# A graph network of eight rounds: which engine issues the loads, when the sums are cleared, and how the transformer's denominators are turned

## What was changed

In the six SAGE rounds ScalarE issues the loads of `h_in`, each behind the copy of the transposed table; in the three rounds with tail "relu" it issues also the loads of `agg_in`, at the start of a unit, and SyncE issues nothing. The clearing stores move behind ScalarE's preparation and behind the first `ends_in` loads. In round 7 the denominators, equal in all partitions, are turned by a transpose of one partition, and one value for each row takes the place of four.

```diff
+    TABLES_BY_ACT = (SAGE,)
+    SUMS_BY_ACT = ("relu",)
 # SyncE
-                    if not isinstance(u, int) or u + 2 <= UNITS:
+                    if kind not in TABLES_BY_ACT and (not isinstance(u, int) or u + 2 <= UNITS):
                         load_h(u + 2)
...
+                if tail in SUMS_BY_ACT:
+                    continue
...
-                load_h(0)
-                load_h(1)
+                if kind not in TABLES_BY_ACT:
+                    load_h(0)
+                    load_h(1)
 # TensorE, rows_out
-                        last = pe.matmul(pe_bank[2 + q][:, k * HEADS:(k + 1) * HEADS], den[q][:, k * P:(k + 1) * P],
-                                         head_pick[:], start=True, stop=True, skip_group_check=True)
+                        if r == R_TR:
+                            last = pe.transpose(pe_bank[2 + q][:, k:k + 1], den[q][0:1, k * P:(k + 1) * P], ident[0:1, 0:1])
+                        else:
+                            last = pe.matmul(pe_bank[2 + q][:, k * HEADS:(k + 1) * HEADS], den[q][:, k * P:(k + 1) * P],
+                                             head_pick[:], start=True, stop=True, skip_group_check=True)
 # ScalarE
             act.wait_ge(filled, FILLS)
-            for t, first, p, j in [(t, *z) for t in range(2) for z in big_zero]:
-                act.dma_start(agg[t][...], zeros[0:p, 0:j * P]).then_inc(zeroed, 16)
...
+            act.wait_ge(ends_in, 32)
+            for t, first, p, j in [(t, *z) for t in range(2) for z in big_zero]:
+                act.dma_start(agg[t][...], zeros[0:p, 0:j * P]).then_inc(zeroed, 16)
             act.wait_ge(tables_done, 1)
...
-                def front(u, r=r):
+                def front(u, r=r, kind=kind):
...
+                    if kind in TABLES_BY_ACT and (not isinstance(u, int) or u + 1 <= UNITS):
+                        load_h(u + 1)
+
+                def load_h(u, r=r, h_of=h_of):
+                    for s in range(2):
+                        act.wait_ge(htp_ready[s], htp_ready.at(r, u))
+                        act.sem_inc(act_turn, 1)
+                        act.dma_start(flat(h_in[s], width(u, s)), group_dram(h_of, u, s)).then_inc(h_loaded[s], 16)
+
+                def load_sums(u, r=r):
+                    for s in range(2):
+                        act.wait_ge(sum_ready[s], sum_ready.at(r, u))
+                        act.sem_inc(act_turn, 1)
+                        act.dma_start(flat(agg_in[s], width(u, s)), group_dram(agg[order(r)], u, s)).then_inc(agg_loaded[s], 16)
+
+                def before_units(i, r=r, tail=tail):
+                    if tail in SUMS_BY_ACT:
+                        for q in range(2):
+                            act.wait_ge(scattered[q], scattered.at(r, i))
+                        act.sem_inc(act_turn, 1)
 
                 def unit(u, r=r, tail=tail, h_to=h_to):
                     ahead = not isinstance(u, int) or u + 1 <= UNITS
+                    if tail in SUMS_BY_ACT:
+                        load_sums(u)
                     if ahead and tail != "gat":
                         front(u + 1)
...
+                if kind in TABLES_BY_ACT:
+                    if r > 0:
+                        for s in range(2):
+                            act.wait_ge(stored[s], stored.at(r, 0))
+                    load_h(0)
...
-                schedule(act, r, {SAGE: sage_pair, GAT: gat_pair, TR: tr_pair}[kind], lambda i: None, unit)
+                schedule(act, r, {SAGE: sage_pair, GAT: gat_pair, TR: tr_pair}[kind], before_units, unit)
 # VectorE, divided_rows
+                    per_row = HEADS if r == R_GAT else 1
+                    n = CPB * per_row
...
-                    dve.tensor_tensor(y_rows[q][:].rearrange("p k (h d) -> p (k h) d", h=HEADS),
-                                      pe_bank[q][:].rearrange("p (n d) -> p n d", d=HDIM),
-                                      den_inv[q][:, 1].unsqueeze(2).to_broadcast([P, CPB * HEADS, HDIM]),
+                    dve.tensor_tensor(y_rows[q][:].rearrange("p k (h d) -> p (k h) d", h=per_row),
+                                      pe_bank[q][:].rearrange("p (n d) -> p n d", n=n),
+                                      den_inv[q][:, 1, 0:n].unsqueeze(2).to_broadcast([P, n, P // per_row]),
                                       ALU.mult).then_inc(y_ready[q], 1)
```

More of the change, by code:

```diff
@@ L286, in gnn_kernel @@
         pool_turn, sp_turn, dve_turn = sem("pool_turn"), sem("sp_turn"), sem("dve_turn")
+        act_turn = sem("act_turn")
         gidx_ready = Stage([sem(f"gidx_ready{q}") for q in range(2)], all_edges, PAIRS + 1)
@@ L533, in load_h, with unit @@
                         sp.dma_start(flat(h_in[s], width(u, s)), group_dram(h_of, u, s)).then_inc(h_loaded[s], 16)
-                def unit(u, r=r, res_of=res_of):
+                def unit(u, r=r, res_of=res_of, kind=kind, tail=tail):
                     for s in range(2):
@@ L544, in unit @@
                             sp.dma_start(flat(res_in[s], width(u, s)), group_dram(res_of, u, s)).then_inc(res_loaded[s], 16)
-                    if not isinstance(u, int) or u + 2 <= UNITS:
+                    if kind not in TABLES_BY_ACT and (not isinstance(u, int) or u + 2 <= UNITS):
                         load_h(u + 2)
+                if kind == TR and tail in SUMS_BY_ACT:
+                    load_attr(0)
+                    with sp.Fori(0, PAIRS - 1) as i:
+                        load_attr(i + 1)
+                if tail in SUMS_BY_ACT:
+                    continue
                 if kind == TR:
@@ L920, in _ @@
             act.wait_ge(filled, FILLS)
-            for t, first, p, j in [(t, *z) for t in range(2) for z in big_zero]:
-                act.dma_start(agg[t][first:first + p * j].rearrange("(p j) f -> p (j f)", j=j),
-                              zeros[0:p, 0:j * P]).then_inc(zeroed, 16)
             for to, bank, col in ([(w0_t, pe_bank[0], 0), (w_r[R_GAT], pe_bank[0], P), (wq_t, pe_bank[1], 0),
@@ L931, in _ @@
             act.activation(cols[:, C_BATT:C_BATT + 1], o_bank[0][:, P:P + 1], ACT.Copy).then_inc(prep_act, 1)
+            act.wait_ge(ends_in, 32)
+            for t, first, p, j in [(t, *z) for t in range(2) for z in big_zero]:
+                act.dma_start(agg[t][first:first + p * j].rearrange("(p j) f -> p (j f)", j=j),
+                              zeros[0:p, 0:j * P]).then_inc(zeroed, 16)
             act.wait_ge(tables_done, 1)
             for r in range(NR):
-                kind, tail, _, _, h_to, _, _, _ = ROUNDS[r]
+                kind, tail, h_of, _, h_to, _, _, _ = ROUNDS[r]
                 act.wait_ge(keep_in, 16 * len([x for x in keep_loads if x <= r]))
@@ L1405, in divided_rows @@
                 def divided_rows(i, q, r, st):
+                    per_row = HEADS if r == R_GAT else 1
+                    n = CPB * per_row
                     dve.wait_ge(yp_ready[q], yp_ready.at(r, i + 1))
-                    st.done(dve.tensor_scalar(den_inv[q][:, 0], pe_bank[2 + q][:, 0:CPB * HEADS], 1e-10, None, ALU.max))
-                    st.done(dve.reciprocal(den_inv[q][:, 1], den_inv[q][:, 0]))
+                    st.done(dve.tensor_scalar(den_inv[q][:, 0, 0:n], pe_bank[2 + q][:, 0:n], 1e-10, None, ALU.max))
+                    st.done(dve.reciprocal(den_inv[q][:, 1, 0:n], den_inv[q][:, 0, 0:n]))
                     dve.wait_ge(scattered[q], scattered.at(r, i))
-                    dve.tensor_tensor(y_rows[q][:].rearrange("p k (h d) -> p (k h) d", h=HEADS),
-                                      pe_bank[q][:].rearrange("p (n d) -> p n d", d=HDIM),
-                                      den_inv[q][:, 1].unsqueeze(2).to_broadcast([P, CPB * HEADS, HDIM]),
+                    dve.tensor_tensor(y_rows[q][:].rearrange("p k (h d) -> p (k h) d", h=per_row),
+                                      pe_bank[q][:].rearrange("p (n d) -> p n d", n=n),
+                                      den_inv[q][:, 1, 0:n].unsqueeze(2).to_broadcast([P, n, P // per_row]),
                                       ALU.mult).then_inc(y_ready[q], 1)
```

## What the kernel has to compute

```python
def sage_conv(x, src, dst, W_l, b_l, W_r):            # rounds 0-1, then normalised by the row's norm
    agg = segment_sum(x[src], dst)                    # rounds 2-5 (4 layers) end in relu(...)
    mean = agg / maximum(cnt, 1.0)[:, None]
    return mean @ W_l + b_l + x @ W_r
x = layernorm(x + two sage rounds)
x = layernorm(x + four sage rounds)
# round 6: attention over `cols`, 4 heads, a denominator for each head
x = layernorm(x + norm(relu(num / denom[:, :, None] + x @ W1.T + b1)) * scale + offset)
# round 7: transformer attention, one denominator for each destination
w = ex / denom[dst]
agg = segment_sum(v * w[:, None], dst)
h = relu(agg + x @ Wskip.T + bskip)
x = layernorm(x + batch_norm(h))
```

## Where the time went without the edit

| what | value |
| --- | --- |
| time, median of 3 (range) | 17267.99 us (17247.09 to 17273.83) |
| the profiled execution | 17308.87 us, span 17307.1 us |
| busy PE / DVE / ACT / POOL | 8892.8 / 7397.6 / 4983.6 / 7443.3 us |
| share of the span | 51% / 43% / 29% / 43% |
| mean granted TensorE clock | 0.664 of full speed |
| DMA, mean | 120 GB/s, 2071 MB |
| 0 to 182 us, stretch view | VectorE busy 9.88 us, 381 GB/s |

### Profiler output for the unedited kernel

The page is one execution under the profiler, slowest core; times in us unless marked ns, Lnnn a source line. Parts: engine busy times, 40 slices in busy tenths (PEclk is TensorE's granted clock), DMA queues, the critical chain, the costliest instruction groups (busy, mean ns, idle before and its releaser), DMA issues. The chain is left out here.

```text
span 17307.1 us, 216243 instructions
## 1 busy us (share of the span) xinstructions
PE 8892.8 (51%) x39191; PEld 6202.3 (36%) x39290; DVE 7397.6 (43%) x20909; ACT 4983.6 (29%) x11680; POOL 7443.3 (43%) x7460
## 2 busy tenths in 40 slices
PE   3664344444344345445545544454444437777765
PEld 1121133433333344334434433343333323444444
DVE  3664233434454112111212223447777764444456
ACT  0000012223444122122212213344555541222247
POOL 0545554344321654454465455423333326554410
PEclk9776556666666566666656756666666656677766
DMA  5000134424444245334524534553333331233457
GB/s 246 1 3 1 40 106 133 146 90 129 133 140 133 70 139 170 107 116 157 160 86 149 170 95 150 172 192 122 112 111 115 111 111 45 74 93 105 124 180 249
DMA packets 1168750, 2071.12 MB, mean 120 GB/s; under 512 B 283745, under 2 KB 292466, under 8 KB 1155794
## 3 DMA queue, kind: packets, MB, share of 16 engines
q1 hardware_dynamic: 662400, 1128.29, 21.5%
q10 hardware_dynamic: 267958, 563.32, 8.4%
q0 software_dynamic: 238336, 378.92, 8.0%
HBM read 1358.91 MB, written 772.63 MB: 123 GB/s over the span
## 5 line engine op out<-in xcount | busy, mean ns | idle before, releaser
L618 POOL DMA_INDIRECT agg<-y_rows,s_idx x3136 | 3231.7, 1031 | 5718.9 <-ACT y_rows L943 2686.0
L859 PE MATMUL o_bank<-b_parts,ones_parts 3*128 3x512 bf16 (+1 forms) x1568 | 794.7, 507 | 4044.7 <-ACT h_t L1016 3055.8
L862 PE MATMUL o_bank<-w_r,h_t 128*128 128x128 f32 x12544 | 2631.9, 375 | 0.0
L1523 DVE TENSOR_TENSOR total<-o_bank,agg_in 128x512 f32<-128x512 f32 (+1 forms) x1568 | 1049.4, 688 | 3380.2 <-DMA agg_in<-agg 1996.0
L862 PEld LDWEIGHTS o_bank<-w_r,h_t 128*128 128x128 f32 x12544 | 2243.6, 268 | 544.8 <-issue 543.9
L1016 ACT ACTIVATE h_t<-ht_bank 128x512 f32<-128x512 f32 (+1 forms) x1568 | 873.5, 592 | 3988.0 <-remote 2820.8
L859 PEld LDWEIGHTS o_bank<-b_parts,ones_parts 3*128 3x128 bf16 (+1 forms) x1568 | 149.2, 95 | 4402.1 <-ACT h_t L1016 3329.5
L943 ACT ACTIVATE y_rows<-edge_bank,inv 128x128 f32<-128x128 f32 x2352 | 657.7, 373 | 2618.0 <-remote 1468.7
L768 PE MATMUL edge_bank<-w_l,run 128*128 128x128 f32 x4704 | 966.8, 385 | 814.7 <-DVE run L1362 714.2
L609 POOL DMA_INDIRECT gath<-node_a,g_idx x1176 | 1123.0, 955 | 534.4 <-issue 353.3
L609 POOL DMA_INDIRECT gath<-node_x,g_idx x784 | 783.2, 999 | 1121.0 <-PE edge_bank L805 664.8
(11 more groups left out here) (249 smaller groups left out, 14580.7 us busy)
## 6 DMA issues: line engine op xcount, KB each, us to landing
agg_in<-agg SPq DMA_DIRECT2D x1560, 256.0 KB
node_a<-h_out ACTq DMA_DIRECT2D x780, 256.0 KB
h_in<-node_a SPq DMA_DIRECT2D x780, 256.0 KB
node_x<-h_out ACTq DMA_DIRECT2D x390, 256.0 KB
h_in<-node_x SPq DMA_DIRECT2D x390, 256.0 KB
node_b<-h_out ACTq DMA_DIRECT2D x390, 256.0 KB
h_in<-node_b SPq DMA_DIRECT2D x390, 256.0 KB
agg<-zeros ACTq DMA_DIRECT2D x96, 1024.0 KB
```

The source lines that it names most:

```text
L618: pool.indirect_dma_start(agg[order(r)], bass.IndirectOffsetOnAxis(s_idx[q][:, k:k + 1], 0), y_rows[q][:, k, :], None, bounds_check=N - 1, ...
L859: pe.matmul(o_bank[s][0:p, :], ones_parts[:, 0:p], b_parts[:, r, :].unsqueeze(1).to_broadcast([3, RPP, P]), start=True, stop=False, skip_g ...
L862: last = pe.matmul(o_bank[s][0:p, j * P:(j + 1) * P], h_t[s][:, j, 0:p], w_r[r][:], start=False, stop=j == RPP - 1, skip_group_check=True)
L1523: dve.tensor_tensor(flat(total[s], p), o_bank[s][0:p, :], flat(agg_in[s], p), ALU.add).then_inc(sum_ready[s], 1)
```

## A guess before measuring

The prediction summed by place, taking VectorE's waits for loads at the start as all on the path: 17268 - 145 (start) + 25 (sort) - 60 (SAGE rounds) - 15 (transformer round) = 17073 us, between 16840 and 17300.

## On the chip

About level: a run takes 0.3% more time than it did.

The changed kernel took 17318.79 us in the median (17282.04 to 17339.78, 11 runs) and the kernel before 17267.99 us: a ratio of 1.003 with a 95% interval of 1.002 to 1.004. It is slower, by 0.3%.

A forecast was written before the change was run, and what follows sets the result against it.

The forecast's parts named there:

- nearly neutral per pair: Relu rounds: sums issued by ScalarE only after y_rows; with the tables moved, 0.2 us gained a pair, 60 us over six SAGE rounds.
- The way to slower: Relu rounds: late sums hold VectorE's scan 3.5 us a pair, about 515 us, less 135 elsewhere: 17650 us; slower had 0.22.
- The tables: SAGE rounds: SyncE's table load blocks the next sums, VectorE idles 7.3 us; ends where SyncE keeps the sums.
- The start: Before the sort: clearing behind the input loads cuts VectorE's waits from 169.8 to about 80 and 59.4 to about 5: -145 us.
- a sort slowed by the clearing: Sort: clearing now overlaps it and slows its small stores for a while; 25 us given back.
- The denominators: Transformer round: 784 of 1568 denominator matmuls become one-partition transposes; 0.3 us for each of 98 blocks, half on the path: 15 us.

## Review

### Why the prediction was wrong

The forecast was 17073 us, between 16840 and 17300, with 0.72 for faster; the time is 17318.79 us and the kernel is slower.

**The main cause.** In the three relu rounds ScalarE issues the loads of the sums in its own program order: behind `y_rows` of the pair, and behind the copies, the relu and the stores of the unit before. VectorE needs these sums before its next scan, and the scatters hang on that scan. Over the second of these rounds VectorE's wait for the sums grew from 491 to 739 us. The three rounds took 4672.5 us with the change and 4429.5 us before. With the sums alone given back to SyncE they took 4334.2 us and the kernel 0.978 of the time before. With SyncE issuing the sums, but held back to nearly the same place by two waits (for both blocks of `y_rows` of the pair and for the rows that the relu of the unit before finishes), these rounds stood at 1573.4 us each. In the same job a relu round took 1412.4 us with the sums on SyncE and no such waits, and 1539 us with the sums on ScalarE.

**The step that failed.** The prediction saw that the sums would be issued only after `y_rows` instead of ahead of them, and called it "nearly neutral per pair, since a stretch of idle time follows"; it took 0.2 us gained a pair, 60 us over the six SAGE rounds. These rounds lost 305 us instead, 243 of them in the three relu rounds. Measured against the sums on SyncE, the cost is 338 us over 3 x 49 pairs, 2.3 us a pair. The idle time was no slack. It was the wait of the chain itself, scatters for `y_rows`, `y_rows` for the scan, the scan for the last unit's sum, and the late load came at its end: ScalarE resumed at 8155.5 us and issued the load 4.8 us later. Nor did the prediction count the second half of the order, the relu and the stores of the unit before: with the sums on SyncE, a wait for the rows of that relu alone cost 48 us a round. The way to slower that it named, the sums too late for the scan by 3.5 us in each pair, 515 us, had the right mechanism, but its size was 1.5 times the 338 us and 2.1 times the 243 us; slower had a chance of 0.22.

**The tables.** The prediction held that a load of the table in SyncE's stream blocks the sums behind it. That was right: with late clearing and the denominators alone the kernel took 17059.69 us, and with the tables also on ScalarE 16927.7 us. Of the 132 us, the relu rounds give 112 and the relu and layer norm round 72, while the two norm rounds lose some 28 each. But half of the gain in the relu rounds needs the sums on a stream that is free to run ahead. With the sums on ScalarE, the tables there too made the relu rounds 55 us and the relu and layer norm round 11 us shorter, and the norm rounds 62 us longer: in the changed kernel the tables gained almost nothing.

The Trainium skill, "DMA: Bandwidth & Descriptors", section "Issuing engines are not separate DMA queues", says that issuing from several engines saves only the time the sequencer takes to initiate a transfer. The runs agree as far as the queue goes: the slow place costs as much on SyncE's queue as on ScalarE's. They differ on what the choice is worth: the same loads in another stream moved the kernel by some 2.5% (1.003 against 0.978 of the kernel before), through the instructions that stand ahead of them.

**The start.** The prediction let the inputs land sooner without the clearing stores beside them, -145 us, and gave back 25 us for a sort slowed by the clearing, -120 in all; measured were -209. The two waits shrank by 194 us, as the first fell to 31.7 us and not to 80, and the sort was not slowed but began its gathers another 15 us sooner. Mechanism right, size too small.

**The denominators.** For the shorter denominator products 15 us were taken; from the first gather of the transformer round to the batch statistics it was 2440.7 us before and 2383.5 after, 57 us less (2378.6 us with late clearing and the new denominators alone). The rows over that round (busy us, mean ns, idle us before), before:

```profile
L783 PEld LDWEIGHTS edge_bank<-head_pick,den 128*128 128x128 f32 x784 | 136.1, 261 | 0.0
L783 PE MATMUL edge_bank<-head_pick,den 128*128 128x4 f32 x784 | 129.4, 288 | 0.0
...
L1408 DVE TENSOR_SCALAR den_inv<-edge_bank 128x16 f32<-128x16 f32 x98 | 16.9, 172 | 127.7 <-issue 56.9 <-remote 37.5 <-PE edge_bank L783 33.2
```

and after:

```profile
L794 PE MATMUL edge_bank<-ident,den 1*128 1x1 f32 x392 | 47.9, 222 | 0.0
L794 PEld LDWEIGHTS edge_bank<-ident,den 1*128 1x128 f32 x392 | 39.7, 171 | 24.1 <-issue 24.1
...
L1452 DVE TENSOR_SCALAR den_inv<-edge_bank 128x4 f32<-128x4 f32 x98 | 15.5, 158 | 83.2 <-remote 42.9 <-PE edge_bank L794 35.6 <-issue 4.0
```

The records halve from 784 to 392, where only a shorter duration had been expected, and VectorE's idle time before the division falls by 44.5 us, three times the term. That the program has four products for each block both times, and each old one has two records, the prediction overlooked. The matmuls alone shrank from 129.4 to 47.9 us, 0.8 us for each of the 98 blocks where 0.3 had been taken. Why the records halve was not tested.

So the start and the denominators gained 131 us more than the forecast, and the SAGE rounds cost 365 us more (+305 instead of -60). The 131 us hid a good third of that error.

### What to carry to other kernels

Ask of a moved load not only what it leaves behind but what stands ahead of it in the new stream: a load that feeds the critical chain belongs on an engine that has nothing else to do, and the loads that can wait move away from it. Idle time after the spot of a delay is slack only if something else than the delayed chain ends it; follow the releasers round one whole period first. A change of several parts is read by stage: here -209, +243, -54 and +62 us made +0.3%, and one part taken back made -2.2%.

### What the runs showed of the hardware

- Large stores slow other transfers' issue, not only their landing. Beside 104 clearing stores, most of 1 MB, SyncE issued its input loads from 6.2 to 160.7 us, and VectorE started on the last one 26.9 us after its issue; with the stores behind them, the issue ran from 6.2 to 41.7 us, and it was 4.0 us.
- The clearing beside the sort took nothing from it: tables 194 us earlier, first gather 209 us earlier.
- In the pairs of the relu rounds read here ScalarE stands still for 7 to 16 us at a time, and the trace names no local releaser ("remote"): 15.52 us until 8155.5 with the change, 1.3 us after the last of GpSimd's gathers, and 7.15 us until 8151.7 before it, 3.1 us after them. No run tells its cause. The Trainium skill, "Runtime: NRT & Kernel Launch", section "Instruction fetch mechanics", says that a taken branch out of the two pages held forces a fetch before execution goes on; the schedule has loops and branches in each pair, but whether this is that wait was not tried.
